# Two heads instead of two key halves in each pair of the first maxima, and a new order of the steps

### What is the reference?

```python
def _L0_conv_ref(x, W_proj, b_proj, W_out, b_out):
    xs = x.reshape(b, c, s).transpose(0, 2, 1)          # 1024 tokens, 128 channels
    qkv = (xs @ W_proj + b_proj).reshape(b, s, HEADS, 3 * DIM_HEAD)
    q, k, v = jnp.split(qkv, 3, axis=-1)
    w = jnp.einsum('bshd,bthd->bsth', q, k) * SCALE
    w = jax.nn.softmax(w, axis=2)                       # over the keys: each query needs its maximum
    res = jnp.einsum('bsth,bthd->bshd', w, v).reshape(b, s, HEADS * DIM_HEAD)
    out = res @ W_out + b_out + xs
def _L1_conv_ref(x, w_qkv, w_dw, w_pw, w_proj):
    qkv = _conv(x, w_qkv)                               # 1x1, 384 channels
    agg = _conv(_conv(qkv, w_dw, groups=384, pad=2), w_pw, groups=48)
    # relu on q and k of heads of 8; vk = v k^T, out = vk q, divided by its last row
    return x + _conv(out, w_proj)
x = _L1_conv_ref(_L0_conv_ref(x, ...), ...)
```

### What was edited?

Three things change. In the first group a pair holds two heads of one half of the keys instead of two halves of one head; each reduction gives two maxima (128x2) over 512 keys each, and one small reduction at the end joins the halves. The transpose of the maxima waits for that reduction. And `SCHEDULE` is a new order throughout: `load_rest` (15 small loads of weights) goes from the front to slot 5, and the products that turn or use late weights (`w_proj`, `w_qkv`, `beff`) go from the front to the tail, to slot 1 and to slot 16. The numbers of `mx` steps ahead of the first `scores` are 26 in both.

```diff
 # Front.
-load_x.0 warm load_bias warm load_x.1 warm*6 kf.0.0 warm*2 k.0.0 kf.0.1 qf.0.0 warm load_rest q.0.0 mx*3 warm*3 k.0.1
-mx*2 load_stack.0.0.0 v.0.1 warm*2 w_proj.0.0 mx*2 q.0.1 warm w_qkv.0.0 mx*2 k.1.0 warm*3 fills.0 load_stack.0.1.k
-mx*2 beff.0.0 v.0.0 fills.1 mx*2 warm*3 mx*2 k.1.1 mx warm v.1.0 load_stack.0.1.0 mx*2 mxT.0.0 mx load_stack.0.0.k
-q.1.0 mx*2 q.1.1 mx*2 v.1.1 mx*2 warm*2 mx mx_rows.0
+warm*6 load_x.0 warm*2 k.0.0 kf.0.0 load_bias qf.0.0 q.0.0 mx*2 k.0.1 mx*2 warm kf.0.1 load_x.1 mx*2 warm v.0.1 mx*2
+load_stack.0.1.0 fills.0 q.0.1 warm mx*2 k.1.0 warm mx*2 v.0.0 load_stack.0.1.k mx*2 k.1.1 warm mx*2 v.1.0 q.1.0 mx
+warm*2 fills.1 mx*2 mxT.0.0 mx warm*2 mx v.1.1 mx warm*2 load_stack.0.0.k q.1.1 warm mx warm*2 mx warm mx*2 warm
+load_stack.0.0.0 mx_rows.0
 # Slot 0.
-scores mx*2 scores warm mx load_stack.0.1.1
+scores mx*2 scores load_stack.0.1.1 mx load_stack.0.0.1
 # Slot 1.
-scores mx*2 scores weigh mx
+scores mx*2 scores mx w_qkv.0.0
...
 # Slot 5.
-scores mx*3 scores mx weigh*2 mx*2 mxT.0.1
+scores mx scores mx load_rest weigh mx
 # Slot 6.
-scores scores mx weigh mx*2 mx_rows.1
+scores mxT.0.1 scores mx*2 mx_rows.1 weigh mx
...
 def mx_tile(g, j):
 
     if g == 0:
-        return j % QUAD, j // QUAD, 0
+        pairs = QUAD // 2
+        return j % pairs * 2, j // pairs % (HALF // 128), j // (pairs * HALF // 128)
     return j // HALVES // (width(g) // 128), j // HALVES % (width(g) // 128), j % HALVES
...
                     g = group_at(b, i)
                     if g == 0:
                         pe.wait_ge(consts_ready, 1)
-                    if g == 0:
-                        pe.wait_ge(mx_taken, mx_to(1))
-                    need(pe, mx_col_ready, g)
+                    pe.wait_ge(mx_col_ready, g + 1)
...
                         wait_unit_free(pe, "qf", 0, 0)
+                        wait_unit_free(pe, "kf", 0, kh)
                         wait_bank(step)
-                        rows = slice(32 * head, 32 * head + 2 * DH)
-                        for kh in range(HALVES):
-                            wait_unit_free(pe, "kf", 0, kh)
-                            ins = pe.matmul(pair_banks[COUNT.bank[step]][:, kh, :], qf[rows, tile(qt)],
+                        for i in range(2):
+                            rows = slice(32 * (head + i), 32 * (head + i) + 2 * DH)
+                            ins = pe.matmul(pair_banks[COUNT.bank[step]][:, i, :], qf[rows, tile(qt)],
                                             kf[rows, half(kh)], start=True, stop=True)
                         ins.then_inc(mx_full, 1)
                         continue
...
                     if g == 0:
-                        dve.tensor_reduce(mx_col[:, 0, at:at + 1], pair_banks[COUNT.bank[step]], AX.XY,
+                        heads = mx_half[:, 0, :, kh].rearrange("p (h q) -> p q h", h=QUAD)
+                        dve.tensor_reduce(heads[:, qt, head:head + 2], pair_banks[COUNT.bank[step]], AX.X,
                                           ALU.max).then_inc(mx_taken, 1)
-                        continue
-                    dve.tensor_reduce(mx_half[:, g % 2, at, kh:kh + 1],
-                                      banks[COUNT.bank[step]], AX.X, ALU.max).then_inc(mx_taken, 1)
+                    else:
+                        dve.tensor_reduce(mx_half[:, g % 2, at, kh:kh + 1],
+                                          banks[COUNT.bank[step]], AX.X, ALU.max).then_inc(mx_taken, 1)
```

More of the change, by code:

```diff
@@ L202 @@
+load_stack.0.1.0 fills.0 q.0.1 warm mx*2 k.1.0 warm mx*2 v.0.0 load_stack.0.1.k mx*2 k.1.1 warm mx*2 v.1.0 q.1.0 mx
+warm*2 fills.1 mx*2 mxT.0.0 mx warm*2 mx v.1.1 mx warm*2 load_stack.0.0.k q.1.1 warm mx warm*2 mx warm mx*2 warm
+load_stack.0.0.0 mx_rows.0
 # Slot 0.
-scores mx*2 scores warm mx load_stack.0.1.1
+scores mx*2 scores load_stack.0.1.1 mx load_stack.0.0.1
 # Slot 1.
-scores mx*2 scores weigh mx
+scores mx*2 scores mx w_qkv.0.0
 # Slot 2.
-scores mx scores mx*3
+scores mx*2 scores weigh mx*2
@@ L208 @@
 # Slot 3.
-scores mx weigh mx padding mx scores mx
+scores mx scores mx*2 weigh mx*2
 # Slot 4.
-scores mx*2 load_stack.0.0.1 weigh mx scores mx
+scores scores mx*3 weigh mx*2
 # Slot 5.
-scores mx*3 scores mx weigh*2 mx*2 mxT.0.1
+scores mx scores mx load_rest weigh mx
 # Slot 6.
-scores scores mx weigh mx*2 mx_rows.1
+scores mxT.0.1 scores mx*2 mx_rows.1 weigh mx
 # Slot 7.
-scores scores mx*2 weigh mx*3
+scores mx scores mx*2 weigh mx*3
 # Slot 8.
-scores scores mx*2 weigh mx o_copy.0
+scores scores mx weigh mx*3
@@ L220 @@
 # Slot 9.
-scores mx scores mx*3
+scores scores mx*2 weigh o_copy.0 den_out.0 mx
 # Slot 10.
-scores mx weigh scores mx load_stack.1.0.0 mx*2
+scores mx scores mx load_stack.1.0.k mx load_stack.1.0.0 weigh mx*3
 # Slot 11.
-scores mx den_out.0 scores mx weigh mx
+scores scores mx*2 weigh mx
 # Slot 12.
-scores scores mx*3 den_inverse.0 weigh mx*2
+scores scores mx den_inverse.0 mx*2 weigh mx*2
 # Slot 13.
-scores scores mx*2 weigh mx*2 load_stack.1.0.k mx den_back.0 den_spread.0
+scores scores mx*2 weigh mx mxT.0.2
@@ L230 @@
 # Slot 14.
-scores scores mxT.0.2 weigh mx mx_rows.2
+scores scores mx*2 weigh mx
 # Slot 15.
-scores scores mx*3 normed.0 weigh*2 mx*2
+scores mx den_back.0 scores mx*2 weigh mx mx_rows.2 mx*2
 # Slot 16.
-scores mx scores mx*2 weigh o_copy.1 mx
+scores scores mx*2 den_spread.0 normed.0 weigh*2 mx beff.0.0 mx o_copy.1
 # Slot 17.
-scores mx scores mx*2 weigh mx*2 den_out.1 den_inverse.1 den_back.1 den_spread.1
+scores den_out.1 scores mx*3 den_inverse.1 weigh den_back.1 mx*2
 # Slot 18.
-scores scores mx*3 load_stack.1.1.0 weigh mx
+scores scores mx*2 weigh mx*3 den_spread.1
@@ L240 @@
 # Slot 19.
-scores scores mx*3 weigh mx
+scores scores mx*2 weigh mx*2
 # Slot 20.
-scores mx*2 scores mx weigh normed.1
+scores mx normed.1 weigh scores mx*2 load_conv_w padding wout.0.0
 # Slot 21.
-scores mx*2 pw_full wout.0.0 scores mx load_stack.1.1.k
+scores mx*2 pw_full scores qkv.0.2 pool.0.0.1 mx*2
 # Slot 22.
-scores mx qkv.0.2 mx*2 dve.0.0.1 pool.0.0.1 scores mxT.0.3 mx weigh*2 mx pool.0.0.1*2 mx pool.0.0.1 mx_rows.3
+scores scores mxT.0.3 mx_rows.3 dve.0.0.1 pool.0.0.1 mx weigh*2 mx
@@ L248 @@
 # Slot 23.
-scores scores mx*2 qkv.0.0 mx
+scores mx scores mx dve.0.0.1 qkv.0.0 mx*2
 # Slot 24.
-scores mx scores mx pool.0.0.0 mx weigh mx*2 dve.0.0.0 pool.0.0.0 qkv.0.4 dve.0.0.2 mx
+scores scores mx dve.0.0.1 qkv.0.4 dve.0.0.0 pool.0.0.0 mx*2 pool.0.0.2*2 weigh load_stack.1.1.0 pool.0.0.2 mx*2 weigh
+o_copy.2 mx load_stack.1.0.1 mx
 # Slot 25.
-scores scores pool.0.0.2 mx*2 weigh o_copy.2 mx*2
+scores scores pool.0.0.2*2 mx*3 weigh den_out.2 pool.0.0.2 mx
 # Slot 26.
-scores den_out.2 mx dve.0.0.2 pool.0.0.2 scores pool.0.0.2 mx pool.0.0.2 weigh mx pool.0.0.2
+scores den_inverse.2 scores load_stack.1.1.k mx*3 pool.0.0.0 weigh mx
@@ L256 @@
 # Slot 27.
-scores den_inverse.2 mx*2 scores pool.0.0.2 dve.0.0.1 mx weigh*2 mx*2
+scores mx scores mx rnm.0.0 dve.0.0.2 mx*2 den_back.2
 # Slot 28.
-scores scores mx*3 weigh pool.0.0.1
+scores scores mx*2 weigh mx
 # Slot 29.
-scores dve.0.0.2 mx scores mx rnm.0.0 pool.0.0.0 mx dve.0.0.2
+scores dve.0.0.1 scores mx*2 mxT.1.0 weigh*2 mx_rows.4 pool.0.0.1 mx pool.0.0.0*2
 # Slot 30.
-scores pool.0.0.2*2 scores mx mxT.1.0 pool.0.0.0 load_conv_w pool.0.0.0 mx weigh*2 mx*2 den_back.2
+scores scores den_spread.2 mx*3 weigh mx*2 dve.0.0.2 pool.0.0.0 pool.0.0.2 pool.0.0.0 conv_w
@@ L264 @@
 # Slot 31.
-scores mx_rows.4 mx*2 scores mx weigh mx den_spread.2 mx*2 pool.0.0.0 pool.0.0.1 weigh o_copy.3 mx*2
+scores scores mx*2 weigh
 # Slot 32.
-scores den_out.3 scores mx*2 dve.0.0.1 rnm.0.1 den_inverse.3 normed.2
+scores mx*3 pool.0.0.2 weigh mx*2 pool.0.0.0 o_copy.3 scores
 # Slot 33.
-scores scores mx*3 pool.0.0.0*2 weigh den_back.3
+scores mx rnm.0.1 pool.0.0.0 mx den_out.3 mx scores den_inverse.3 den_back.3
 # Slot 34.
-scores pool.0.0.0 mx*2 scores mx den_spread.3 mx pool.0.0.0 weigh load_stack.1.1.1 mx
+scores normed.2 mx*3 weigh pool.0.0.2 scores mx
@@ L272 @@
 # Slot 35.
-scores mx scores pool.0.0.2 mx*2 weigh normed.3 mx*2
+scores pool.0.0.0 pool.0.0.1 mx*2 weigh scores mx pool.0.0.0
 # Slot 36.
-scores dve.0.0.0 pool.0.0.0*3 wout.0.1 mx scores mx qkv.0.1 mx
+scores den_spread.3 mx*2 weigh*2 pool.0.0.0 pool.0.0.1 normed.3 pool.0.0.2*2 mx*2 wout.0.1 mx*2 scores qkv.0.1 mx
+pool.0.0.1
 # Slot 37.
-scores mx scores dve.0.0.1 dve.0.1.0 pool.0.0.2 mx rnm.0.2 load_stack.1.0.1 mx pool.0.0.2 conv_w weigh pool.0.0.1 mx
-pool.0.0.1
+scores scores mx mxT.1.1 weigh mx*2
@@ L279 @@
 # Slot 38.
-scores scores mxT.1.1 mx*2 weigh pool.0.1.0 weigh mx_rows.5 mx*3
+scores rnm.0.2 load_stack.1.1.1 dve.0.1.0 mx pool.0.0.1 scores dve.0.1.0 mx weigh pool.0.1.0 mx dve.0.0.1 qkv.0.3
+pool.0.0.2
 # Slot 39.
-scores scores mx*2 weigh dve.0.0.2
+scores mx_rows.5 load_conv.0 mx*2 rnm.0.3 mx scores mx
 # Slot 40.
-scores mx*2 qkv.0.3 load_conv.0 pool.0.0.0 mx scores mx pool.0.1.0 rnm.0.3 mx*2 weigh mx dve.0.1.0 pool.0.1.0
```

(69 more changed lines are left out.)

### What does the profiler show before the change?

The page is one execution under the profiler, slowest core; times in us unless marked ns, Lnnn a source line. Parts: engine busy times, 40 slices in busy tenths (PEclk is TensorE's granted clock), DMA queues, the critical chain, the costliest instruction groups (busy, mean ns, idle before and its releaser), DMA issues.

```text
span 326.5 us, 6421 instructions; the slowest of 8 cores (321.9 to 326.5 us)
## 1 busy us (share of the span) xinstructions
PE 316.3 (97%) x2248; PEld 147.8 (45%) x2248; DVE 278.9 (85%) x510; ACT 232.2 (71%) x345; POOL 145.4 (45%) x147
## 2 busy tenths in 40 slices
PE   6999999999999999999999999999998999999996
PEld 2344443323223333323334444555454569574883
DVE  4077799999999899999899998979998798999884
ACT  1425848577676599999999979986996927554531
POOL 4365175000000055684778888699032241375510
PEclk9999999999999999999999999999999999999999
DMA  5319702015202710032402405320082002300101
GB/s 113 103 53 142 97 14 88 0 40 109 16 5 18 131 18 6 3 18 15 103 3 51 114 5 95 88 13 8 2 199 58 4 2 65 83 0 2 36 33 64
DMA packets 18960, 16.43 MB, mean 50 GB/s; under 512 B 8640, under 2 KB 15088, under 8 KB 18928
## 3 DMA queue, kind: packets, MB, share of 16 engines
q1 hardware_dynamic: 18504, 16.02, 26.2%
q10 hardware_dynamic: 424, 0.00, 0.1%
HBM read 1.76 MB, written 1.05 MB: 9 GB/s over the span
## 4 chain that ended last, share of the span: by engine, by line
PE 75%; SPq 9%; DVE 6%; DMA 5%; issue 3%; ACT 1%; POOL 0%; POOLq 0%; DVEq 0%; ACTq 0%
PE o_misc L1291 12%; PE st L1273 12%; PE mxs L1250 9%; SPq L883 6%; PE o_misc L1130 4%; PE o_misc L1250 3%; DVE mx_half L1572 3%; DMA o_spread<-o_sb 2%; PE st L1032 2%; PE mxs L1130 2%; PE st L1224 2%; PE mxs L1241 2%; PE o_misc L1092 2%; PE o_misc L1098 2%; SPq L926 2%
## 5 line engine op out<-in xcount | busy, mean ns | idle before, releaser
L1016 POOL TENSOR_TENSOR dw<-dw,dw_product 128x448 f32<-128x448 f32 (+3 forms) x95 | 113.1, 1200 | 141.1 <-ACT dw_product L1430 100.2
L1572 DVE TENSOR_REDUCE mx_half<-mxs 128x1 f32<-128x512 f32 x172 | 112.2, 681 | 5.1 <-PE mxs L1250 4.5
L1391 ACT ACTIVATE probs<-st 128x1024 f32<-128x1024 f32 x86 | 84.9, 1027 | 24.1 <-PE st L1273 23.8
L1273 PE MATMUL st<-q_stack,k_stack 99*128 99x512 bf16 (+1 forms) x320 | 71.9, 336 | 1.4 <-DMA q_stack<-mx_part 1.4
L1616 DVE SCALAR_TENSOR_TENSOR dw<-padded,w_dw_sb,dw 128x448 f32<-128x448 f32 (+3 forms) x105 | 68.6, 682 | 2.8 <-POOL dw L1016 1.8
L1430 ACT ACTIVATE dw_product<-padded,w_dw_sb 128x448 f32<-128x448 f32 (+3 forms) x95 | 60.6, 674 | 6.9 <-POOL dw L1016 6.3
L1250 PE MATMUL mxs<-k_stack,q_stack 96*128 96x512 bf16 x172 | 59.1, 381 | 0.0
L1291 PE MATMUL o_misc<-probs,v_sb 128*32 128x512 f32 (+1 forms) x432 | 45.1, 513 | 0.0
L1273 PEld LDWEIGHTS st<-q_stack,k_stack 99*128 99x128 bf16 x320 | 29.6, 97 | 31.3 <-ACT probs L1391 5.1
L1572 DVE TENSOR_REDUCE mx_half<-o_misc 128x1 f32<-128x512 f32 x52 | 35.6, 684 | 2.7 <-PE o_misc L1250 2.3
L1250 PEld LDWEIGHTS mxs<-k_stack,q_stack 96*128 96x128 bf16 x172 | 16.0, 97 | 40.4 <-DVE mx_half L1572 24.6
(11 more groups left out here) (225 smaller groups left out, 408.7 us busy)
## 6 DMA issues: line engine op xcount, KB each, us to landing
q_stack<-dw SPq DMA_DIRECT2D x48, 64.0 KB, 2.6
k_stack<-dw SPq DMA_DIRECT2D x24, 128.0 KB, 4.7
k_stack<-padded SPq DMA_DIRECT2D x32, 81.0 KB, 2.1
k_stack<-padded SPq DMA_DIRECT2D x16, 126.0 KB, 2.4
k_stack<-padded SPq DMA_DIRECT2D x16, 72.0 KB, 2.1
x_all<-in_x SPq DMA_DIRECT2D x4, 256.0 KB, 5.2
o_spread<-o_sb SPq DMA_DIRECT2D x24, 32.0 KB, 3.2
out<-x_all SPq DMA_DIRECT2D x3, 256.0 KB, 2.0
```

Source lines behind the costliest of these rows:

```text
L1016: pool.tensor_tensor(acc, acc, dw_product[:, adds % PRODUCTS, 0:n], ALU.add).then_inc(pool_adds, 1)
L1273: ins = pe.matmul(to, k_stack[0:STACK + PARTS, b, quad * QUAD + h, tile(kt)], q_stack[0:STACK + PARTS, hf, quad * QUAD + h, at], start=Tru ...
L1391: act.activation(probs_of(s, i), st[:, heads, :], ACT.Exp, scale=SCALE).then_inc(probs_ready, 1)
L1572: dve.tensor_reduce(mx_half[:, g % 2, at, kh:kh + 1], banks[COUNT.bank[step]], AX.X, ALU.max).then_inc(mx_taken, 1)
```

### How long did it take before?

| | |
|---|---|
| median of 3 runs | 327.49 us (326.8 to 380.02) |
| the profiled execution, its own time | 328.28 us |
| its span, slowest core (all: 321.9 to 326.5) | 326.5 us |
| TensorE busy | 316.3 us (97%) |
| VectorE busy | 278.9 us (85%) |
| ScalarE busy | 232.2 us (71%) |
| GpSimd busy | 145.4 us (45%) |
| mean granted TensorE clock, all cores | 0.999 to 1.000 |

### What was expected?

The prediction said VectorE sets the front's pace and waits for TensorE. First scores 6.5 us earlier, less about 1 us behind, gave net 5.5 us: 327.5 - 5.5 = 322.0 us, range 317.0 to 327.5.

### Did it help?

Run time went down by 2.7%.

| | before | after |
|---|---|---|
| median | 327.49 us | 318.04 us (317.89 to 319.32) |
| ratio to before, 95% interval | | 0.973 [0.968, 0.978] |
| the profiled execution, its own time | 328.28 us | 318.02 us |
| its span, slowest core | 326.5 us | 316.3 us |
| mean span of the eight cores | 323.4 us | 315.3 us |

The kernel is 2.7% faster. Timed once more beside the kernel before, on another occasion, it took 318.42 us, a ratio of 0.975 [0.971, 0.979]. Single executions disturbed by a lower clock on one die (349.35 us, 380.02 us and the like) are left out of these ratios, which leaves only 326.80 and 327.49 us of the kernel before on the first occasion.

The account below looks back on a forecast made before the run.

Parts of the forecast that it names:

- The waits for the pairs are what can be gained: First group, 14 to 49 us: sixteen reductions total 19.5 us; 6.5 us go to waits for matmul pairs and small copies.
- A pair in half the time: First-group pairs: two heads in two row groups make a pair ready in about half the 2.0 us before.
- The first reduction 2.5 us earlier: Front: first pairs need only the first half of the keys, removing a 1.13 us projection; reduction some 2.5 us earlier.
- 4 us less of waits behind the first reduction: Among the sixteen reductions: 4 us less waiting, with three weight products gone from the front; the last ends near 36 us.
- 1 us given back behind the front: Behind the first scores: about 1 us lost to weight products now inside the attention, where they fill no gap.
- The sum: Whole kernel: first scores 6.5 us earlier, less about 1 us behind them, net 5.5 us, giving 322.0 us.
- the likeliest case named: Whole kernel: time within 2% of the kernel before, chance 0.57.
- The other side: Second group's row moves: fifteen weight loads hold the DMA queue 6.9 us, tail loses a few us; 329 us, no separate chance.

### Why was the prediction right in its cause and short in its size?

The main cause of the outcome is the new pairs. With them alone, in the old order, the kernel took 318.35 us, a ratio of 0.978 [0.9745, 0.9823], of the 0.973 [0.968, 0.978] of the whole change. From the first to the last of the sixteen first reductions it takes 24.8 us before and 18.0 us after on every core.

- **The waits for the pairs are what can be gained: right, though the opening words were not.** The prediction opened by saying that VectorE sets the pace there and waits for TensorE, and then counted 6.5 us of waits and copies between its reductions as what the change can take. With the old pairs and reductions of 0.69 instead of 1.22 us each, the sixteen still took 23.4 us, so the waits for TensorE were the limit. The new kernel is the other way round: the reductions start 1.13 to 1.44 us apart, and 1.8 us of waits are left of 7.9, of which 1.2 stand ahead of the first reduction.
- **A pair in half the time: right.** On core 6 the first pair took 2.0 us from its first matmul to its reduction, now 1.2. The 24 matmul records of one pair of banks were busy for 11.8 us and are now busy for 6.8, at an unchanged 0.6 us each, since the two heads of a pair stream through different row groups together. The Trainium skill, TensorE: Matmul & The Clock Gate, part 3 "Packing small matmuls — row/col tiling", says that matmuls on different tiles of the array run at the same time, and that the tile follows from where the operands start, at partition 0, 32, 64 or 96; the trace agrees. The Trainium skill, TensorEngine Tiling (Array Packing), section "PSUM Bottleneck", warns that reading the results out may then become the limit; the trace agrees, with reductions of 1.22 us back to back.
- **The first reduction 2.5 us earlier: true of one core, not of the chip.** The prediction read core 6, where it went from 16.6 to 14.0 us. On core 1 it went from 12.7 to 13.3, later by 0.6 us, and the mean gain is 1.3 us (14.0 to 12.8 over three profiled executions with either front). In the kernel before cores 2 and 6 were 2 to 4 us behind the others at this point: their first projection took 2.05 us instead of 1.02 on core 1, so TensorE ran at its lower clock there, and core 6 was such a core in both kernels, which by luck gave the forecast number. What failed in this term is that one projection less means an earlier start everywhere: the new order begins with a projection that waits for VectorE's copies of the second part of the weights, and on core 1 it starts at 6.41 us, where the first one started at 4.89, and on the mean core at 6.3 instead of 5.4.
- **4 us less of waits behind the first reduction: the step that failed, a term that was too small.** It was 6.8 us from the first to the last of the sixteen. The prediction laid sixteen reductions of 1.22 us end to end, 19.5 us, and took the other 6.5 us for waits and copies; but reductions that wait for nothing start 1.14 us apart, so 7.7 us of the 24.8 was other time. Of its 6.5 us it kept 2.5 although the three copies of weights (1.25 us) had left; 0.9 us is what was left. With 0.7 us more from the last reduction to the first scores, these start at 40.04 us on core 6, where 42.1 was forecast: 8.6 us of lead instead of 6.5.
- **1 us given back behind the front: wrong in sign on the slowest core.** From the first to the last scores it takes 0.4 us more there, from the last scores to the end 2.0 us less (1.5 more and 2.2 less on the mean core). The slots did grow, as said, and the tail shrank by more. With the new front but the old slots and tail, and the weight products in them, the kernel took 320.76 us (a ratio of 0.985), against 318.04 (0.973) for the whole change; its slots were 2.3 us longer than with the weights in the front, where 1 us was forecast. The prediction had treated the new tail as neutral.
- **The sum.** 8.6 us of lead and 1.6 behind it are the 10.2 us by which the slowest core's span fell, where 5.5 us were forecast; the median fell by 9.4 us to 318.04 us, inside the range of 317.0 to 327.5, but the likeliest case named was a change within 2%, and the kernel is 2.7% faster.
- **The other side (fifteen loads hold the DMA queue, 329 us): did not happen.** The fifteen loads hold the queue from 45.88 to 54.92 us in the new kernel, 9.0 us and not 6.9, but the row moves of the second group are issued only at 57.23 us, when the queue is free again. Putting them and the three weight products back in the front made the kernel slower, not faster: 321.63 us, with a mean span 2.0 us longer on the cores with an undisturbed clock.

What the order adds to the pairs is small and not resolved by the times: 0.9 us by the mean spans of four executions with the pairs alone and nine of the whole change, 1.6 to 2.2 us by those of the profiled ones. The order without the pairs took 339.96 us; in its profiled execution the granted clock fell on three cores, and on the five others the mean span was 322.5 us, against 323.4 before.

### What carries over to other kernels?

Where small contractions (32 rows here) feed a reduction, put matmuls of different row groups in the same step: pairs in one row group were what VectorE waited for, and turning the loop round cost one reduction of 0.19 us and no new matmul. To find who sets the pace of such a loop, shorten the engine that looks busy: halving each reduction left the loop at 23.4 of 24.8 us. And read such stretches on all cores: one core's late start (16.6 against 12.7 us) came with a clock that rose late on that core, and is no part of the schedule.

### What did the runs show of the hardware that was not expected?

The granted clock can fall by half under a TensorE that is busy all the time. In the new order with the old pairs it fell at 19.0 us of core 4 and stayed at 0.50 (1.2 GHz) for 37.5 us, with PE busy 37.50 of 37.50 us; TensorE had been busy without a gap from 10 us on (from 14.7 to 20 us PE was busy 5.30 of 5.30 us). Core 3 was as busy from 10 us on, with the same program, and kept 1.00. All four executions of that kernel took 337.84 to 341.42 us. With the new pairs and the weights early, two cores ran some microseconds at 0.50 as well (mean granted clock 0.989 and 0.994), but not in the same way: there TensorE had just been idle for 1.8 us, and the six other cores had the same idle time and kept their clock. In the profiled executions of the whole change no core fell; in those of 318.52 and 319.32 us one core has a mean of 0.995. The kernels that fell most had a front of gapless matmuls; but so had the kernel before on core 1 (PE busy 5.30 of 5.30 us from 14.7 to 20 us) with the clock at 1.00, so the amount of work alone is not shown to be the cause, and no further run was made on it. The Trainium skill, TensorE: Matmul & The Clock Gate, section "What's actually happening", lets the clock fall after idle time. The two falls with the weights early fit that, though six cores with the same idle time did not fall; the falls of the new order with the old pairs came out of full activity, against it, and there the measurement decides.

A granted clock of 1.00 in a view's first microseconds can be no record at all: on core 6 of the kernel before the first projection took 2.05 us instead of 1.02 under a printed 1.00, and the trace's first clock record begins at 10.9 us.
